# Context loaded by feature behind three quarters of x, a norm by pairs shared with ScalarE, and the first head's products among the last turns of x

### What is the reference?

```
x, ctx: (8, 256, 512) float32
q   = layernorm(x, axis=-1)                    # over the 512
k = v = ctx as (8, 32 heads, 8, 512)
kv  = einsum('bhil,bhjl->bijhl', k, v)         # 8 x 8 products per head
y   = causal convolution of kv over the 512 with the head's 512 taps, + kv * D
out = einsum('bijhl,bhil->bjhl', y, q)
x   = x + out
# then: a feed-forward part that routes to 16 experts, a second mixing with ctx, a second feed-forward part
```

### What was edited?

- The host hands ctx over already turned, as two halves of the 256 axis (heads 0 to 15, heads 16 to 31), each 128 partitions x 32 x 128 floats. SyncE loads each half by one DMA straight into `ct`. `cin`, TensorE's turns of ctx and ScalarE's copies of them are gone.
- SyncE's order: the taps go out to HBM first, then it waits for the third group of x, issues the first half, the three strips, the second half, and waits for the second half before it issues the weights of the feed-forward part. Strip 3 and what follows stand behind these.
- The norm of x runs by pairs of tiles. VectorE takes the statistics; GpSimd makes rstd and -mean * rstd; ScalarE normalises three of four tiles, VectorE the third of each four. Statistics of pair n wait until ScalarE has normalised pair n - 2.
- ScalarE doubles head 0's context columns behind pair 4 and head 1's behind pair 6, GpSimd multiplies kv of head 0 between the roots of pairs 5 and 6. TensorE does six of head 0's ten products ahead of turns 12 and 13 of x and four ahead of turns 14 and 15. `END_A` now stands ahead of head 1 on TensorE, whose products go into the banks that the turns of x use.

TensorE's list, at the start of the program, before: `cin` is ctx, `xn` the normalised x, `kv` and `strip` the operands of the convolution. The first rows stand in a loop over four groups.

The diff, cut to its core (the declarations of semaphores, the helpers that are no longer called, and the host's transposition of ctx are left out):

```diff
-            for g in range(GROUPS):
-                for j in range(GROUP):
...
-                    sp.dma_start(cin[:, j, :], cr[GROUP * g + j]).then_inc(c_in[j], 16)
...
+            def ctx_half(half):
+                sp.dma_start(ct[:, :].rearrange("p (m c) -> p m c", m=MB)[:, :, half * P:(half + 1) * P], ctx_in[half])\
+                    .then_inc(ct_in[half], 16)
+
+            sp.wait_ge(kern_ready, 1)
+            sp.dma_start(bass.AP(toep, 0, [[P + DIM, HEADS], [1, P + DIM]]), kern[:, :]).then_inc(toep_written, 16)
+            sp.wait_ge(x_in[2], 16)
+            ctx_half(0)
             sp.wait_ge(toep_written, 16)
             for h in range(3):
                 sp.dma_start(strip[:, h, :], strip_of(h)).then_inc(strip_in[h], 16)
 
+            ctx_half(1)
+            sp.wait_ge(ct_in[1], 16)
             for dst, src in ((ewf[:, :, :], ew), (rwf[:, :, :], rw.rearrange("p (k e) -> p k e", k=KB)), (rbb[:, :], rb), (ebb[:, :], eb), (bitc[:, :], bits)):
...
-            ln_rstd(pool, "A")
-            after(pool, END_A)
-
...
+            for n in range(TILES // 2):
+                s = slice(2 * (n % 2), 2 * (n % 2) + 2)
+                pool.wait_ge(lx_var, n + 1)
+                pool.tensor_tensor(rstd[:, s], vare[:, 0, s], mhalf[:, s], ALU.pow).then_inc(lx_pow, 1)
+                pool.wait_ge(lx_pow, n + 1)
+                pool.tensor_tensor(nmr[:, s], vare[:, 1, s], rstd[:, s], ALU.mult).then_inc(lx_rstd, 1)
+                if n == 5:
+                    kv_of(0)
+
...
-            for h in range(3):
-                kv_of(h)
+            kv_of(1)
+            kv_of(2)
             for h in range(HEADS):
...
-            for g in range(GROUPS):
-                for j in range(GROUP):
-                    act.wait_ge(ctx_turned, raised(ctx_turned) + GROUP * g + j + 1)
-                    act.activation(turned(ct, GROUP * g + j), split(banks[:, j, :]),
-                                   ACT.Copy).then_inc(ct_copied, 1)
-                for j in range(GROUP):
-                    act.wait_ge(xa_turned, raised(xa_turned) + GROUP * g + j + 1)
-                    act.activation(turned(qt, GROUP * g + j), split(banks[:, 4 + j, :]),
-                                   ACT.Copy).then_inc(qt_copied, 1)
-            after(act, END_A)
+            def apply_x(n):
+                act.wait_ge(lx_rstd, n + 1)
+                for t in (2 * n, 2 * n + 1):
+                    j = t % GROUP
+                    if j != 2:
+                        act.wait_ge(xa_turned, raised(xa_turned) + t + 1 - GROUP)
+                        act.activation(xn[:, j, :], xres[:, t, :], ACT.Identity,
+                                       bias=nmr[:, j:j + 1], scale=rstd[:, j:j + 1]).then_inc(xa_act, 1)
+
+            def keep_q(t):
+                act.wait_ge(xa_turned, raised(xa_turned) + t + 1)
+                act.activation(turned(qt, t), split(banks[:, 4 + t % GROUP, :]), ACT.Copy).then_inc(qt_copied, 1)
 
...
             def doubled_k(h):
+                if h == 0:
+                    act.wait_ge(ct_in[0], 16)
+                if h == HEADS // 2:
+                    act.wait_ge(ct_in[1], 16)
                 if h >= 2:
...
-            for h in range(3):
-                doubled_k(h)
+            apply_x(0)
+            for n in range(1, TILES // 2):
+                apply_x(n)
+                keep_q(2 * n - 2)
+                keep_q(2 * n - 1)
+                if n == 4:
+                    doubled_k(0)
+                if n == 6:
+                    doubled_k(1)
+            keep_q(TILES - 2)
+            keep_q(TILES - 1)
+            after(act, END_A)
             doubled_q(0)
+            doubled_k(2)
             for h in range(HEADS):
                 spread(h)
...
+            def turn_q(n):
+                for t in (2 * n, 2 * n + 1):
+                    if t % GROUP == 2:
+                        pe.wait_ge(xa_vec, t // GROUP + 1)
+                    else:
+                        pe.wait_ge(xa_act, t + 1 - (t + 2) // GROUP)
+                    pe.wait_ge(qt_copied, raised(qt_copied) + t + 1 - GROUP)
+                    turn(pe, 4 + t % GROUP, split(xn[:, t % GROUP, :]), xa_turned)
+
+            def conv(h, rows):
+
                 u = h % 2
-                pe.wait_ge(strip_in[h % 3], 16 * (h // 3 + 1))
-                pe.wait_ge(kv_ready, h + 1)
-                if h >= 2:
-                    pe.wait_ge(y_free, h - 1)
-                for lb in range(KB):
+                if rows[0] == 0:
+                    pe.wait_ge(strip_in[h % 3], 16 * (h // 3 + 1))
+                    pe.wait_ge(kv_ready, h + 1)
+                    if h == 1:
+                        after(pe, END_A)
+                    if h >= 2:
+                        pe.wait_ge(y_free, h - 1)
+                for lb in rows:
                     dst = banks[:, 4 * u + lb, :].rearrange("p (b c) -> p b c", b=BATCH)[:, :, 0:PAIRS]
                     for m in range(lb + 1):
                         far = (lb - m) * P
                         mm = pe.matmul(dst, strip[:, h % 3, far:far + P],
                                        view(kv, h % 3, m * BATCH * PAIRS, [[PAIRS, BATCH], [1, PAIRS]]),
                                        start=m == 0, stop=m == lb)
-                mm.then_inc(conv_done, 1)
+                if rows[-1] == KB - 1:
+                    mm.then_inc(conv_done, 1)
+
+            for n in range(6):
+                turn_q(n)
+            conv(0, (0, 1, 2))
+            turn_q(6)
+            conv(0, (3,))
+            turn_q(7)
+            for h in range(1, HEADS):
+                conv(h, (0, 1, 2, 3))
             after(pe, END_CONV)
...
-            for g in range(GROUPS):
-                dve.wait_ge(x_in[g], 16)
-                ln_stats(dve, "A", g, lambda j: xres[:, GROUP * g + j, :], lambda j: None, EPS)
-                for j in range(GROUP):
-                    dve.wait_ge(xa_turned, raised(xa_turned) + GROUP * g + j + 1 - GROUP)
-                    ln_apply(dve, "A", j, xres[:, GROUP * g + j, :])
+
+            def apply_x(n):
+                t = 2 * n
+                if t % GROUP == 2:
+                    dve.wait_ge(lx_rstd, n + 1)
+                    dve.wait_ge(xa_turned, raised(xa_turned) + t + 1 - GROUP)
+                    dve.tensor_scalar(xn[:, 2, :], xres[:, t, :], mom[:, 2, 0:1], rstd[:, 2:3],
+                                      ALU.subtract, ALU.mult).then_inc(xa_vec, 1)
+
+            for n in range(TILES // 2):
+                s = 2 * (n % 2)
+                if n % 2 == 0:
+                    dve.wait_ge(x_in[n // 2], 16)
+                if n >= 2:
+                    dve.wait_ge(xa_act, 2 * n - 2 - (n - 1) // 2)
+                for j in range(2):
+                    i = dve.bn_stats(stat6[:, s + j, :], xres[:, 2 * n + j, :])
+                i.then_inc(lx_stats, 1)
+                dve.wait_ge(lx_stats, 2 * n + 1)
+                for j in range(2):
+                    i = dve.bn_aggr(mom[:, s + j, :], stat6[:, s + j, :])
+                i.then_inc(lx_stats, 1)
+                dve.wait_ge(lx_stats, 2 * n + 2)
+                dve.tensor_scalar(vare[:, 1, s:s + 2], mom[:, s:s + 2, 0], -1.0, None, ALU.mult)
+                dve.tensor_scalar(vare[:, 0, s:s + 2], mom[:, s:s + 2, 1], EPS, None, ALU.add).then_inc(lx_var, 1)
+                if n >= 1:
+                    apply_x(n - 1)
+            apply_x(TILES // 2 - 1)
             after(dve, END_A)
```

More of the change, by code:

```diff
@@ L123, in build @@
             ("kern", [HEADS, P + DIM], F32), ("dcol", [HEADS, 1], F32))
-        cin, = place(W_AT + 1024, ("cin", [P, GROUP, DIM], F32))
         xth, = place(XH_AT, ("xth", [P, KB * TOKENS], F32R))
@@ L227, in build @@
         passed = sem("passed")
-        ln = {st: {k: sem(f"{st}_{k}", 1 if k == "xn" else 0) for k in ("stats", "var", "rstd", "xn")} for st in "A"}
-        x_in, c_in = sems("x_in", 4), sems("c_in", 4, 16)
-        ctx_turned, ct_copied = sem("ctx_turned", GROUP), sem("ct_copied", GROUP)
+        x_in, ct_in = sems("x_in", 4), sems("ct_in", 2)
+        lx_stats, lx_var, lx_pow, lx_rstd, xa_vec, xa_act = (
+            sem(n) for n in ("lx_stats", "lx_var", "lx_pow", "lx_rstd", "xa_vec", "xa_act"))
         xa_turned, qt_copied = sem("xa_turned", GROUP), sem("qt_copied", GROUP)
@@ L292, in hold @@
             eng.sem_inc(passed, 1)
-        def ln_stats(dve, st, g, src, ready, eps, wait=True):
-            s = ln[st]
-            dve.wait_ge(s["xn"], raised(s["xn"]) + GROUP * g)
-            dve.sem_inc(passed, 1)
-            for j in range(GROUP):
-                ready(j)
-                i = dve.bn_stats(stat6[:, j, :], src(j))
-            i.then_inc(s["stats"], 1)
-            dve.wait_ge(s["stats"], 2 * g + 1)
-            dve.sem_inc(passed, 1)
-            for j in range(GROUP):
-                i = dve.bn_aggr(mom[:, j, :], stat6[:, j, :])
-            i.then_inc(s["stats"], 1)
-            dve.wait_ge(s["stats"], 2 * g + 2)
```

(34 more changed lines are left out.)

12 lines of the change are left out of this document (1 added, 11 removed).

### What did one profiled run look like?

One profiled execution on the slowest core, in us unless ns is written; L12 is line 12 of the kernel. 1 busy time (PEld: TensorE's weight loads), 2 busy tenths in 40 slices (PEclk: granted clock), 3 DMA queues, 4 the chain that ended last, 5 costly groups with the idle time before them and its releaser, 6 DMA issues.

```text
span 1122.0 us, 13371 instructions
## 1 busy us (share of the span) xinstructions
PE 1062.5 (95%) x4924; PEld 861.9 (77%) x4924; DVE 603.7 (54%) x1040; ACT 447.7 (40%) x801; POOL 608.7 (54%) x438
## 2 busy tenths in 40 slices
PE   5799999578998999999999999999999999999997
PEld 5677777455677988887778888888888888888886
DVE  5399999855884563578442442424424253242223
ACT  4454454342165656645342332233222332322232
POOL 1488997211032466122166776667766776767662
PEclk9899999788998999999999999999999999999999
DMA  9211221000011010005132222433224323232211
GB/s 312 97 56 50 65 57 38 1 1 1 0 38 39 1 39 30 1 1 221 40 115 100 77 71 78 147 148 113 72 104 155 117 108 101 76 108 90 87 55 38
DMA packets 24560, 85.49 MB, mean 76 GB/s; under 512 B 3168, under 2 KB 3824, under 8 KB 23728
## 3 DMA queue, kind: packets, MB, share of 16 engines
q1 hardware_dynamic: 22384, 80.45, 21.1%
q10 hardware_dynamic: 2112, 4.19, 1.0%
HBM read 74.85 MB, written 9.78 MB: 75 GB/s over the span
## 4 chain that ended last, share of the span: by engine, by line
PE 61%; DVE 1%; POOL 1%; issue 1%; ACT 0%; POOLq 0%
PE banks L331 20%; PE banks L332 20%; PE banks L333 20%; PE banks L326 1%; PE banks L1265 0%; POOL wgl L570 0%; DVE stat L1469 0%; PE banks L1274 0%; POOL gul L596 0%; DVE xres L1840 0%; POOL xtr L553 0%; ACT xn L684 0%; DVE xf L1727 0%; PE banks L1330 0%; DVE zf L1880 0%
## 5 line engine op out<-in xcount | busy, mean ns | idle before, releaser
L1851 DVE TENSOR_TENSOR hf<-banks,silu 128x512 f32<-128x512 f32 x132 | 91.3, 692 | 323.5 <-PE banks L333 322.3
L596 POOL TENSOR_TENSOR gul<-wst,guh 128x1280 fp32r<-128x1280 f32 x44 | 129.9, 2951 | 141.7 <-DVE guh L1734 135.8
L606 POOL TENSOR_TENSOR hl<-hf,hh 128x512 fp32r<-128x512 f32 x129 | 178.3, 1413 | 8.6 <-ACT hh L946 8.6
L988 PE MATMUL banks<-kv,strip 128*128 128x288 f32 x640 | 158.3, 411 | 4.1 <-POOL kv L496 4.1
L946 ACT ACTIVATE hh<-hf 128x512 fp32r<-128x512 f32 x132 | 83.6, 633 | 190.4 <-DVE hf L1851 190.4
L988 PEld LDWEIGHTS banks<-kv,strip 128*128 128x128 f32 x640 | 123.3, 193 | 38.8 <-issue 4.3
L944 ACT ACTIVATE silu<-banks 128x512 f32<-128x512 f32 x132 | 78.9, 598 | 167.0 <-PE banks L333 166.9
L331 PE MATMUL banks<-xf,guh 128*128 128x512 f32 x352 | 137.2, 390 | 0.8 <-POOL gul L596 0.8
L332 PE MATMUL banks<-xf,guh 128*128 128x512 f32 x352 | 137.0, 389 | 0.0
L333 PE MATMUL banks<-xf,gul 128*128 128x512 f32 x352 | 136.9, 389 | 0.0
L530 POOL TENSOR_TENSOR rstd<-vare,mhalf 128x2 f32<-128x2 f32 x32 | 26.2, 818 | 177.2 <-DVE vare L1478 177.2
(11 more groups left out here) (281 smaller groups left out, 2261.7 us busy)
## 6 DMA issues: line engine op xcount, KB each, us to landing
wst<-in_chunk_w SPq DMA_DIRECT2D x44, 960.0 KB, 4.8
strip<-toep SPq DMA_DIRECT2D x32, 256.0 KB, 3.1
xres<-in_x ACTq DMA_DIRECT2D x4, 1024.0 KB, 13.2
cin<-in_ctx SPq DMA_DIRECT2D x16, 256.0 KB, 5.1
xf_s<-xf SPq DMA_DIRECT2D x2, 2048.0 KB, 7.5
out<-xres SPq DMA_DIRECT2D x16, 256.0 KB, 2.1
xf<-xf_s SPq DMA_DIRECT2D x8, 512.0 KB, 5.8
mk<-hot_s SPq DMA_DIRECT2D x14, 256.0 KB
```

Of the source, the lines that this page charges most:

```text
L596: pool.tensor_tensor(gul[:, u, :], wst[:, u, 0:GU_W], f(guh[:, u, :]), ALU.subtract).then_inc(gul_ready, 1)
L606: pool.tensor_tensor(hl[:, u, s, :], hf[:, s, :], f(hh[:, u, s, :]), ALU.subtract)\
L988: mm = pe.matmul(dst, strip[:, h % 3, far:far + P], view(kv, h % 3, m * BATCH * PAIRS, [[PAIRS, BATCH], [1, PAIRS]]), start=m == 0, stop=m ...
L1851: dve.tensor_tensor(hf[:, s, :], banks[:, 7, :], silu[:, s % 2, :], ALU.mult).then_inc(mul_done, 1)
```

### What were the times without the change?

| what | us |
|---|---|
| time, median of 3 runs (lowest to highest) | 1123.99 (1122.95 to 1124.54) |
| the profiled execution's own time | 1123.79 |
| its span, first to last instruction | 1122.0 |
| TensorE, VectorE, ScalarE, GpSimd busy over the span | 1062.5, 603.7, 447.7, 608.7 |

### What was expected?

The convolution runs at a fixed pace, so only its start, set by the fill, can change. Full-clock gain 11.9 us less 2.4 for the clock is 9.5: 1123.8 − 9.5 = 1114.3, range 1109.5 to 1119.0.

### Did it help?

Run time went down by 0.8%.

| | before | after |
|---|---|---|
| median of 4 runs each, us (lowest to highest) | 1123.47 (1121.5 to 1124.54) | 1113.88 (1112.89 to 1114.35) |
| profiled execution: time, span | 1123.79, 1122.0 | 1114.35, 1112.6 |

The ratio is 0.992 with a 95% interval of [0.9905, 0.9936]: 9.6 us faster by the medians, 9.4 by the profiled executions. The forecast was 9.5 us and 1114.3.

What follows compares the result with a forecast made beforehand.

Steps and rivals of the forecast that it cites:

- Start and pace of the norm: Fill: pairs start at 7.8, two pairs take 4.55 us, ScalarE reaches head 0's context doubling at 22.5.
- Landing of ctx: SyncE's first half of ctx: third quarter of x in at 12.2, plus 1.5, 1.2 and 8.4, landing at 23.3 us.
- the row of the hot_s writes: Profile row of four 512 B-run writes, share 0.28 at 67 GB/s, scaled to 251 GB/s for ctx's load.
- GpSimd's block ahead of root 6: Fill: GpSimd multiplies kv of head 0 until 26.4 before pair 6's root, so ScalarE begins pair 6 at 27.5, not 24.9.
- The clock: TensorE in the fill: head 0 all at half clock costs 4.8 us; half of that, 2.4, was taken off the gain.
- The full-clock rival: TensorE keeps full clock through head 0: 11.9 us gained, 1111.9, at best 1110.3; chance 0.20.
- The fill at full clock: End of fill: first products 26.5, last copy 34.2, VectorE on head 0 at 36.95, head 1 at 42.2; gain 11.9 us.
- VectorE's start on head 1 as the yardstick: Start of the heads: whatever VectorE begins head 1 earlier than 54.08, all that follows should come earlier.
- Strip 3 behind the second half: SyncE's queue: second half of ctx at 33.8, strip 3 in at 39.9, fourth head at 44.8; costs nothing by 5 us.
- The slower rival: Strip 3 lands late behind ctx's second half; kernel loses from 17.3 us a half, 1129 at 20 us; chance 0.04.

Runs made afterwards that it cites:

- the one run again: The changed kernel, nothing altered, timed again beside filler turns plus early doubling on the same chip: 1112.91 us, ratio to before 0.9909.
- the early doubling without filler: Changed kernel with head 2's context doubling and the last normalisation moved ahead of ScalarE's last four copies: 1111.65 us, ratio 0.9898.
- the filler: Changed kernel plus 24 transposes of a constant, result unused, between TensorE's turns of x: 1111.81 us, ratio 0.9903.
- ctx earlier: Kernel with the 24 unused transposes, SyncE issuing ctx's first half after the second group of x, not the third: 1112.58 us, ratio 0.9914.
- GpSimd's block later: Kernel with the 24 unused transposes, kv of head 0 moved behind root 6 on GpSimd: 1113.23 us, ratio 0.9924.
- filler and early doubling together: Changed kernel with both the 24 unused transposes and head 2's doubling ahead of the last copies: 1110.55 us beside the changed kernel's 1112.91.

### Why was the prediction right?

The time (1114.3 forecast, 1113.88 measured) and the main mechanism were right: the fill gets shorter, and the pace behind it stays. Several terms were not right, and their errors cancel. That the gain came so close, 9.26 us in the trace against 9.5, is in part luck: at full clock 0.9 more was gained than forecast, ctx then cost 0.8 and the clock 0.3 more.

- **Start and pace of the norm: right, a little slow.** Statistics began at 8.18 (8.0 said), two pairs took 4.76 us (17.54 to 22.30; 4.55 said), and ScalarE was ready to double head 0 at 23.16 (22.5 said).
- **Landing of ctx: nearly right, by errors that go against each other.** 23.3 was said; 23.0 to 24.1 came where SyncE waits for the third group of x. The third group of x was in later, the issue coming at 13.30 instead of 12.2 (12.84 to 13.41 in the other executions that wait for it). The half moved faster, at 293 to 305 GB/s instead of 251: the row of the hot_s writes was the nearest, but writes to HBM are another thing. From issue to use it was 10.8 us (13.30 to 24.08) against the 11.1 that the terms give (1.5 + 1.2 + 8.4); none of the three was measured by itself. By the packet counts of the two pages of the profile (1343 of 8 KB and more, 832 before) the halves went in 512 packets of 8 KB, so 512 B is the length of a run in `ct` and not of a packet. By the Trainium skill ("DMA: Bandwidth & Descriptors", Specifications) 512 B suffices for line rate; the trace puts these loads at about three quarters of the 384 that 2 KB pieces reached, between that rule and my row.
- **GpSimd's block ahead of root 6 as the new wait on the path: wrong.** ScalarE did wait 1.66 us for root 6 and began pair 6 at 28.13 (27.5 said). But with the block behind root 6 the heads came 1.0 later, not earlier. The path goes through kv, the products and the turns behind them; ScalarE's pair 6 has slack: begun 1.85 us earlier, it only made ScalarE wait longer for turn 12.
- **The clock: half right.** It fell, as the forecast has it, and came back before head 1. It cost 2.7 us in the profiled execution and 2.1 in the one run again, against 2.4 said, and 0.7 in the profile of the early doubling without filler. The 2.4 was the half of a bound, so its size is luck. The six products before turn 12 paid for all of it, and the four behind it ran at full clock (2.11 us for 8 records). The full-clock rival was the wrong guess for this kernel and is what the filler made of it. By the Trainium skill ("TensorE: Matmul & The Clock Gate", HAM oscillation) bursts parted by longer waits begin slow again; the traces agree in part. From 24 us on, each of the five profiles of the new norm without filler has slow turns or products, and none of the six with filler has any; but with ctx earlier TensorE waited 2.11 us and its next turns ran at full clock (8 records in 1.09 us).
- **The fill at full clock: right.** With filler and ctx at 23.24 the first products began at 26.49 (26.5 said), the last copy ended at 34.01 (34.2 said: 32.93 + 1.08, head 1 at 34.27), VectorE took up head 0 at 36.64 (36.95 said) and head 1 at 41.94 (42.2 said).
- **VectorE's start on head 1 as the yardstick: wrong.** It came at 45.47 instead of 54.08, 8.6 earlier, yet the last head came 9.26 earlier. In the heads behind it VectorE needs only about 4.72 us a head (45.47, 50.19, 54.90) until it has caught up with TensorE, which takes 4.85. The 0.55 us that VectorE's sum waited for GpSimd (0.4 said, and counted in full) costs nothing by itself: TensorE paces, from its own start on head 1. At full clock the last head came 12.78 earlier, not 11.9.
- **Sum.** 12.8 at full clock with ctx at 23.24, less 0.8 for ctx at 24.08, less 2.7 for the clock: 9.3, against 9.26 in the trace and 9.5 said.
- **Strip 3 behind the second half: right, costs nothing.** The five weight loads began at 33.08 (33.8 said), strip 3 was issued at 36.02 and TensorE's fourth head began at about 48; no wait on it is in the trace. The slower rival needed halves of 17 us; they took 11.3.

What stays open: the 0.28 us that early kv gave with the products behind the turns was seen in one execution each, and in the other runs of that kernel the clock in the fill is not on record. Nor was the filler alone timed beside the changed kernel: the 2.36 us of the pair are for filler and early doubling together.

### What carries over to other kernels?

In a fill ahead of a stage of fixed pace, find the engine that paces the stage (here TensorE, by 4.85 against 4.72 us) and its first instruction that nothing shortens later; a change is worth what it moves that instruction, and waits on the faster engine are made good. Before putting work into gaps, ask what stands behind it in the queue and at which clock it will run: the products in the gaps were worth 3.6 us, and by the traces 2 us more with cheap work that kept TensorE busy. When two kernels differ by 2 us, compare executions whose loads landed at the same moment, on the same chip.

### What the hardware did that was not expected

- The clock's fall in the fill and in the norm behind the heads comes at another moment in each execution: the same 12 records took 5.85 and 5.31 us in two profiles of one kernel, and the mean clock over the 75 us behind the heads lay between 0.78 and 0.82.
- With 24 transposes that nobody reads head 0's first products took 3.15 us instead of 5.85: in the filler kernel they took TensorE's time only where it waited anyway. With ctx earlier this did not hold: eight of them stood ahead of products whose kv was ready.
- Loads into 512 B runs with all DMA engines busy moved 293 to 305 GB/s.
- VectorE's normalisation of a tile took 2.23 and 2.24 us instead of 0.54 in the two profiles where GpSimd's multiplication began 0.06 us behind it (and 0.54 where it began 0.36 us behind it), and a small VectorE instruction 0.72 instead of 0.17 where it began inside that multiplication (GpSimd's block later). All three look as if VectorE waited for GpSimd; no run tests that by itself.
